# A decoder layer on one core: the gate projection in units of four sequences around the convolution, the patch flags behind it, and their prefix sum as matrix products

**Profiler page.** The page is one execution under the profiler, slowest core; times in us unless marked ns, Lnnn a source line. Parts: engine busy times, 40 slices in busy tenths (PEclk is TensorE's granted clock), DMA queues, the critical chain, the costliest instruction groups (busy, mean ns, idle before and its releaser), DMA issues. The chain is left out here.

```text
span 384.8 us, 6955 instructions
## 1 busy us (share of the span) xinstructions
PE 332.5 (86%) x2078; PEld 276.9 (72%) x2079; DVE 221.7 (58%) x447; ACT 150.4 (39%) x383; POOL 202.5 (53%) x342
## 2 busy tenths in 40 slices
PE   2859968899999999999998513999999999999980
PEld 1445536668888888888887312899999999999960
DVE  6888999886666656655664357133444444443431
ACT  2557872704444344433444300243234234234220
POOL 6479980276545545565655204134465465465552
PEclk9959997899999999999999955899999999999995
DMA  7800000606445444444443075301001101001110
GB/s 215 318 1 3 0 0 0 200 25 176 139 129 144 136 145 139 139 145 131 132 129 106 24 271 216 127 14 43 29 29 30 38 27 41 28 20 43 35 40 23
DMA packets 17032, 34.93 MB, mean 91 GB/s; under 512 B 3456, under 2 KB 8455, under 8 KB 16360
## 3 DMA queue, kind: packets, MB, share of 16 engines
q1 hardware_dynamic: 14840, 29.88, 24.9%
q0 software_dynamic: 1872, 4.59, 4.0%
q10 hardware_dynamic: 288, 0.07, 0.1%
HBM read 30.86 MB, written 4.20 MB: 91 GB/s over the span
## 5 line engine op out<-in xcount | busy, mean ns | idle before, releaser
L1346 PEld LDWEIGHTS ps<-stage_b 128*128 128x128 f32 x576 | 68.4, 195 | 2.6 <-DVE stage_b L1105 1.0
L1346 PE MATMUL ps<-stage_b 128*128 128x128 f32 x576 | 68.7, 278 | 1.2 <-ACT stage_b L839 1.2
L1364 PE MATMUL ps<-w,stage_b 128*128 x288 | 65.2, 380 | 0.6 <-DVE stage_b L1130 0.6
L1364 PEld LDWEIGHTS ps<-w,stage_b 128*128 128x128 f32 x288 | 53.3, 190 | 7.5 <-issue 1.0
L962 DVE TENSOR_TENSOR stage_b<-ps,w 112x512 f32<-112x512 f32 x64 | 39.7, 684 | 14.5 <-PE ps L1205 13.2
L597 POOL TENSOR_TENSOR stage_b<-stage_b 112x512 f32<-112x512 f32 x16 | 20.7, 1293 | 49.6 <-PE ps L1259 29.3
L830 ACT ACTIVATE stage_b<-ps,b 128x128 f32<-128x128 f32 x144 | 39.1, 382 | 7.7 <-issue 7.7
L839 ACT ACTIVATE stage_b<-ps 128x256 f32<-128x256 f32 x19 | 7.3, 383 | 82.7 <-PE ps L1333 82.7
L1214 PEld LDWEIGHTS ps<-w 128*128 128x128 f32 x256 | 32.9, 202 | 8.2 <-issue 6.9
L638 POOL DMA_INDIRECT stage_b<-x_rows,stage_b x21 | 31.3, 1492 | 9.7 <-issue 5.4
L1105 DVE COPY stage_b<-w 128x2048 f32 x19 | 24.0, 1269 | 19.5 <-issue 14.3
(11 more groups left out here) (166 smaller groups left out, 529.4 us busy)
## 6 DMA issues: line engine op xcount, KB each, us to landing
w<-in_w SPq DMA_DIRECT2D x16, 512.0 KB, 3.8
w<-in_w SPq DMA_DIRECT2D x16, 256.0 KB, 2.9
w<-in_w SPq DMA_DIRECT2D x4, 1024.0 KB, 8.4
stage_b<-in_ctx SPq DMA_DIRECT2D x16, 224.0 KB, 2.6
w<-in_x_t SPq DMA_DIRECT2D x4, 448.0 KB, 5.5
stage_b<-in_x SPq DMA_DIRECT2D x16, 112.0 KB, 2.0
x_rows<-stage_b SPq DMA_DIRECT2D x16, 112.0 KB, 1.8
w<-in_w_in SPq DMA_DIRECT2D x2, 512.0 KB, 6.5
```

The lines of the kernel that those rows point to most:

```text
L1346: last_ = m.matmul(ps[:, 2 * par + f // 4, (f % 4) * P:(f % 4 + 1) * P], w1_now[par][:, k, f * P:(f + 1) * P], rows_t[:, par, k * P:(k + 1 ...
L1364: last_ = m.matmul(ps[:, 4 + par, 0:D], h_t[:, par, f * P:(f + 1) * P], w2[:, e, f, :], start=(f == 0), stop=(f == FT - 1))
```

**Old kernel.**

| what | value |
|---|---|
| time, median of 3 runs (lowest to highest) | 387.61 us (387.37 to 387.9) |
| the profiled execution: time, span | 386.7 us, 384.8 us |
| busy: PE, PEld, DVE, ACT, POOL | 332.5, 276.9, 221.7, 150.4, 202.5 us |
| mean granted TensorE clock | 0.936 of full |

**Reference program.**

```python
# first block: state space layer, H = 512
xz = einsum('bld,ed->bel', hidden_states, W_in)
x, z = split(xz, 2, axis=1)                    # z is the gate half
x = silu(conv_4_taps(x) + conv_b)
k = _s4d_kernel(log_dt, log_A_real, A_imag, C_re, C_im, L)    # sin, cos, exp of lag x rate
y = irfft(rfft(x, n=2 * L) * rfft(k, n=2 * L), n=2 * L)[..., :L] + x * D
y = y * silu(z)
out = einsum('bhl,dh->bld', y, W_out)

# second block: cross attention by patches
bidx = cumsum(patch_lens, axis=1) - 1
boundary_mask[b, bidx] = 1                     # over positions
plug = clip(cumsum(boundary_mask, axis=1) - 1, 0, plen - 1)
out = depool[b, plug] + rmsnorm(x) @ W_in + b_in   # depool: decaying sum over patches

# third block: of 8 experts (256 -> 1024 -> 256, relu) each token goes through one
```

**Change tried.**

1. The gate projection leaves the steps. It is made in 16 units of one chunk and one feature tile (`a_gate`: two products of 448 columns on PE, one silu of the same width on ACT), kept in `z_chunk`. Units 0 and 1 go behind the first input projections, 2 and 3 behind the convolution, 4 to 10 between the spectra and the first transforms, 11 to 15 into steps 1 and 2. The second half of `w_in` is loaded ahead of the later x pieces for this, and weight pieces 12 to 15 of `w1`, whose room the later gates use, wait for gated sequences.
2. Patch digits and marks go behind the convolution on DVE; the products that sum them on PE lie between gate units. The prefix sum over the 16 low digits is a scan of 256 columns on DVE; over the high digits it is a product with a triangle (`below`) added in PSUM (`counts`), and ACT's copies subtract one and clip (`a_plug`).
3. The phases are computed in turns: four passes in place of seven, with the factor of two pi in the sine's scale.
4. The kernel's products on POOL are four instructions of 1792 columns. Weight scaling (L1012, L1014) moves from DVE to POOL; `fall` is formed on ACT (relu, then the exponential) in step 2; the decay scaling on ACT goes one step later (lag 3). The loop of the convolution is written out in full.

```diff
-        K_PHASE = 7
+        K_PHASE = 4
+        UNITS = HT * NC
+        Z_EARLY, Z_TAIL = 2, 9
...
             for dst, name in ((conv_w, "conv_w"), (conv_b, "conv_b"), (d_skip, "d_skip")):
                 sp.dma_start(dst, ins[name]).then_inc(loaded["conv"], 16)
+            sp.dma_start(w_in[:, :, H:2 * H], ins["w_in"][:, :, H:2 * H]).then_inc(loaded["w_in_z"], 16)
             for c in range(1, NC):
                 load_hid(c)
             sp.dma_start(consts[:, n_early:], ins["consts"][:, n_early:]).then_inc(loaded["consts"], 16)
-            sp.dma_start(w_in[:, :, H:2 * H], ins["w_in"][:, :, H:2 * H]).then_inc(loaded["w_in_z"], 16)
...
+                if b is not None and b >= 13:
+                    load_w1(b, 2 * (b - 7))
...
+                if b <= 12:
+                    load_w1(b, 10 if b == 12 else 0)
...
             for h in range(HT):
-                for a in range(LA):
-                    last = g.tensor_tensor(
-                        k_prods[h][:, a * LO * 2 * MODES:(a + 1) * LO * 2 * MODES].rearrange("p (c m) -> p c m", c=LO),
-                        modes_c[:, h], modes_a[:, h, a].unsqueeze(1).to_broadcast([P, LO, 2 * MODES]), ALU.mult)
-                last.then_inc(k_prod_set, 1)
+                g.tensor_tensor(k_prods[h].rearrange("p (a c m) -> p a c m", a=LA, c=LO),
+                                modes_c[:, h].unsqueeze(1).to_broadcast([P, LA, LO, 2 * MODES]),
+                                modes_a[:, h].unsqueeze(2).to_broadcast([P, LA, LO, 2 * MODES]), ALU.mult)\
+                 .then_inc(k_prod_set, 1)
...
+            def a_gate(unit):
+                act.wait_ge(z_ps, unit + 1)
+                a.activation(z_chunk(unit // HT)[:, :, unit % HT, :],
+                             ps[:, z_bank(unit), 0:CW].rearrange("p (b t) -> p b t", b=CB), ACT.Silu).then_inc(z_set, 1)
...
-            for h in range(HT):
-                a_unit(0, h)
-                if h == 0:
+            for unit in range(UNITS):
+                a_unit(unit // HT, unit % HT)
+                if unit == 0:
                     act.wait_ge(k_phase, K_PHASE)
-                    a.activation(theta, theta, ACT.Sin).then_inc(k_sin, 1)
-                if h == 1:
...
+                    a.activation(theta, theta, ACT.Sin, scale=TWO_PI_BELOW).then_inc(k_sin, 1)
+                if 0 < unit <= Z_EARLY:
+                    a_gate(unit - 1)
...
+                if (pair, q) == (1, 0):
+                    a_gate(14)
+                    for n in range(4, LA):
+                        a_plug(n)
+                    a_gate(15)
+                    act.wait_ge(k_sum, 2 * HT)
+                    act.wait_ge(plug_set, LA)
+                    a.activation(fall, plug, ACT.Relu, bias=const("m_part", L)).then_inc(fall_step, 1)
+                    act.wait_ge(fall_step, 1)
+                    a.activation(fall, fall, ACT.Exp, scale=-DECAY).then_inc(fall_step, 1)
...
-            dve.wait_ge(plug_set, LA)
-            dve.wait_ge(run_set, 2)
-            v.tensor_tensor_scan(plug, run, plug, 0.0, ALU.mult, ALU.add).then_inc(plug_scan, 1)
...
+                if (pair, q) == (0, 0):
+                    dve.wait_ge(at_ps, 1)
+                    v.tensor_scalar(marks, ps[0:LA, 4, 0:NB * LO], 1.0, None, ALU.min).then_inc(mark_set, 1)
+                    dve.wait_ge(mark_set, 1)
+                    v.tensor_tensor_scan(ends_at, const("low_reset", LA), marks, 0.0, ALU.mult, ALU.add).then_inc(at_set, 1)
...
-                    dve.wait_ge(z_set, b + 1)
+                    dve.wait_ge(z_set, HT * (b // CB + 1))
...
-                if isinstance(pair, int) and (pair, q) == (0, 1):
-                    dve.wait_ge(fall_step, 1)
+                if (pair, q) == (1, 0):
+                    dve.wait_ge(fall_step, 2)
+                    dve.wait_ge(plug_set, LA)
                     v.scalar_tensor_tensor(plug, plug, const("part", L), fall, ALU.is_ge, ALU.mult)\
                      .then_inc(decay_set, 1)
...
+            def a_gate(unit):
+                need(pe, z_set, unit - 1)
+                for k in range(DT):
+                    last_ = m.matmul(ps[:, z_bank(unit), 0:CW], w_in[:, k, H + unit % HT * P:H + (unit % HT + 1) * P],
+                                     hid_t[:, k, unit // HT * CW:(unit // HT + 1) * CW],
+                                     start=(k == 0), stop=(k == DT - 1))
+                last_.then_inc(z_ps, 1)
...
+            a_gate(2)
+            a_gate(3)
             turn_kernel(0)
-            transform(0, 0)
-            kernel_spectrum(0)
-            turn_kernel(1)
-            gate_input(0, 0)
-            for h in range(1, HT):
+            for h in range(HT):
+                a_gate(4 + h)
                 kernel_spectrum(h)
                 if h < HT - 1:
                     turn_kernel(h + 1)
+            a_gate(8)
             pe.wait_ge(spec_set, HT)
+            transform(0, 0)
+            a_gate(9)
+            marks_of()
+            a_gate(10)
...
+                if (pair, q) != (0, 0):
+                    transform(pair, q)
+                if (pair, q) == (0, 1):
+                    a_gate(11)
+                    a_gate(12)
+                    counts(0)
+                    counts(1)
+                    a_gate(13)
+                if (pair, q) == (1, 0):
+                    a_gate(14)
+                    counts(2)
+                    counts(3)
+                    a_gate(15)
```

251 lines of the change are left out of this document (128 added, 123 removed).

**Predicted.** TensorE bounds the sequence and expert loops, VectorE the convolution. Inverse transform 15 starts at 92.3 + 1.9 + 94.3 = 188.5 instead of 202.59, 14.1 earlier, 14.9 with the tail: 372.7 us against 387.61, range 366.5 to 380.

**After the run.** The edit saved 4.4% of the run time.

The changed kernel takes 371.81 us (median) against 387.49 us for the kernel before (387.26 to 387.90). Three of its four runs lie at 371.55 to 371.89 us; the fourth, disturbed, took 454.25 us at a mean granted clock of 0.738 and does not enter the ratio. The ratio is 0.956, 95% interval 0.951 to 0.961. The profiled execution took 371.73 us with a span of 369.8 (before: 386.7 and 384.8). Predicted were 372.7 us, range 366.5 to 380.

What follows compares the result with a forecast made beforehand.

Steps and rivals of the forecast that it cites:

- The steps: Sequence loop: the gate projection leaves TensorE, a step goes from 9.08 to 7.30 us, 13 x 1.78; gain 23.1 us.
- Rivals C: Sequence loop: GpSimd takes over as bound, its adds stretched beside VectorE; 401 us, slower; chance 0.06 with other losses.
- D: Sequence loop: something in between holds the step at 7.7 to 8.3 us; 378 to 386 us; chance 0.05.
- The start of the convolution: VectorE has less work ahead of its first tap; unit 4 starts at 23.9 instead of 30.01 us; gain 6.1 us.
- what is late next is ACT: Convolution start: ScalarE's tables, sine and silu 0, ending at 18.8 us, let VectorE start unit 2 at 19.4.
- Rival B: Convolution starts only 2 us earlier, 376.8 us, or no earlier, 378.8; chance 0.15 together with Rival A's longer form.
- The join: Last convolution copy to transform 3: 38.95 us of TensorE work plus 3.0 for half clock; transform 3 comes 7.2 later.
- Rival A: TensorE's clock at the join: no fall, 369.7 us (below 369: chance 0.10), or down one stretch more, 376.1.
- its longer form: Join: TensorE's clock stays down one stretch more, 6.8 us; 376.1 us; chance 0.15 together with Rival B.
- The hand-off at step 2: Step 2: the fall on ScalarE, then VectorE's mask and products 3, delay transform 4 and inverse transform 3; loss 1.9 us.
- The tail: Moving the decay scaling removes 1.1 us of wait in step 16, 0.3 returns in step 18; gain 0.8 us.
- An unchanged expert loop: Expert loop behind the sequence loop: the change edits nothing there, so its time stays; change 0.

Runs made afterwards that it cites:

- the filled tail: The changed kernel with matmuls of 512 columns, result not read, in TensorE's waits of the last three steps; 370.12 us.

**Why the prediction held, point by point.**

- **The steps**, 13 x 1.78 = 23.1: right to 0.1 us. The step is 7.30, TensorE has no gap, and putting the gate back costs 22.8. GpSimd kept 1.8 us of waits a step; one more add costs nothing, three cost 27 us. Rivals C and D fall.
- **The start of the convolution**, 6.1: 6.6 in the profiles, in part by a good draw. The step "what is late next is ACT" holds: ScalarE waits for TensorE's second unit, and silu 0 behind its two tables sets unit 2 (its terms add up to 18.7, not 18.8; it ended at 18.85). Behind unit 2 the price came out near for another reason: not seven activations on ScalarE at 4.55 us but VectorE's own six taps at 4.03 bring unit 4. What the prediction did not see is that the chain begins at TensorE, whose first passes vary: in the nine variants that leave the start alone unit 2 began at 20.1 to 21.2, here at 19.6, so 0.4 to 1.6 us of the 6.6 were luck (the old kernel's start is known from one profile only). No run puts the phases, the digits or the flags back, so what each of them is worth is not shown. Rival B falls.
- **The join**: two terms of the sum mis-sized, both to the good. The half-clock loss was 1.4 instead of 3.0: the fall came, but lasted 2.9 us into the dense work instead of 5.9. The work is 38.2 instead of 38.95. The clock thus lay between the forecast and Rival A's form without a fall; its longer form did not come.
- **The hand-off at step 2**, 1.9: 1.4, for half of the reasons given. The chain that was priced (mask, products 3, GpSimd's adds, inverse transform 3) held nothing up: inverse transform 3 follows transform 4 without a wait, at 99.46. What bound was named beside it, GpSimd's small steps beside VectorE's mask: the scale of the first layer norm. The mask itself took 2.09 instead of the 2.78 of the earlier trace rows. That the size is near is in part luck.
- **The tail**, -0.8: +0.5, the first step that failed. The moved scaling gave its gain, 1.2 by its undoing: up to the third pair of transposes the new tail takes 14.4 us, the old one 15.5. But the clock, which in the old tail had stayed at 1.00, fell at 199.6: from there to the last logits are 8.3 us against 6.8 before, and 6.6 in the filled tail. The prediction priced the clock at the join only.
- **"An unchanged expert loop"**, 0: +1.9, the second step that failed. The code is unchanged, but the first tile ran almost wholly at half clock (6.72 instead of 5.18 us, 1.5), and the rest is 0.4 more in waiting for the first rows (4.10 instead of 3.69). Why the clock fell in the new tail and not in the old, with about the same small share of work in those stretches, and came back later, is open; that it costs what it costs is shown by filling them.

The total was right, by 0.9 us against the median and 0.1 in the profiles, because these errors cancel: 2.8 us at join and stop against 3.2 in tail and experts. That is luck; either group alone would still have stayed inside the stated range.

**What to carry to other kernels.**

Work taken off the engine that bounds a loop is worth its time per pass times the passes, as long as no other engine runs out of waits in that loop: read these waits first (here 1.8 us a step on GpSimd). Work that has to go somewhere belongs into that engine's idle time just ahead of a dense stretch: here it also kept the clock up there, while the same work behind the gap ran in part at half clock. And a change upstream can move the price of an untouched stretch behind it through the clock, as it did here by 1.5 us in the first expert tile: price the first dense work after each sparse stretch at both of TensorE's levels, and look for GpSimd's small steps beside VectorE passes that read two SBUF operands.

**What the hardware showed that I had not expected.**

- In all these executions but one TensorE's first passes of 448 columns ran at half their later rate, 0.75 us each instead of 0.38, at a recorded clock of 1.00, and this lasted until some time between 11 and 15 us; 16 passes took 6.2 to 9.3 us from one execution to the next (7.9 and 8.0 in the profiles of before and after). The transfers beside them were as fast in the quick execution (392 GB/s) as in a slow one (393). The Trainium skill (TensorE: Matmul & The Clock Gate, section What's actually happening) says that the array is throttled by default and that activity releases it; the durations agree with that, the recorded clock does not. Work ahead of them gave a quick start in one execution and not in the other, so what sets the length is open.
- A two-column GpSimd scale stretched from 0.27 to 1.72 us, and a 256-column VectorE multiply from 0.42 to 1.49, when each lay beside a pass of the other engine over SBUF.
- The clock can stay at 1.00 through eleven microseconds in which TensorE is busy for 43% (212.0 to 222.9 before), and fall in a tail that looks alike (1.22 of 3.6 us busy ahead of 199.6 after).
